# Attention scores and row maxima of a two-layer decoder: each head's matmul on its own 32 partitions instead of on a zero-padded 128-partition copy of the keys

## The diff under test

The matmuls that read `kw` read `kst` directly, on the 32 partitions of their own head, with the same 32 partitions of `qst`; the context keys of the second pass are taken from the 32 rows of `kbd` likewise. The maximum over the context keys stays a 128-partition matmul. `kw`, its memset, its semaphores and the 64 transfers are removed; TensorE waits for the evacuation of `kst` in place of the transfers. The last parameter load is still behind the experts' last tile.

```diff
-KR = 4
-        kw = sb("kw", [128, KR, G, S], F16)
-        kw_in = [sem(f"kw_in{n}") for n in range(KR)]
+        def rows_of(g):
+            return slice(32 * g, 32 * g + 32)
-            def widened(j, tag):
-                uses_before = (B * SL if tag == "e" else 0) + j
-                pe.wait_ge(kw_in[j % KR], 64 * (uses_before // KR + 1))
                     if tag == "e":
-                        widened(j, tag)
+                        ready(("stk", tag, b, s))
                 t = claim(pe, ("mx", tag, j, c, g), MAXR[tag])
-                q = qst[:, b, s, c * 128:(c + 1) * 128]
+                w = slice(c * 128, (c + 1) * 128)
                 if g < 0:
-                    pe.matmul(t.ap[:, 0:G * KC], q, kbd[:, b, s], start=True, stop=True).then_inc(t.filled, 1)
+                    pe.matmul(t.ap[:, 0:G * KC], qst[:, b, s, w], kbd[:, b, s], start=True, stop=True).then_inc(t.filled, 1)
                 else:
-                    pe.matmul(t.ap, q, kw[:, j % KR, g], start=True, stop=True).then_inc(t.filled, 1)
+                    r = rows_of(g)
+                    pe.matmul(t.ap, qst[r, b, s, w], kst[r, b, s], start=True, stop=True).then_inc(t.filled, 1)
...
                     g = 2 * gp + i
-                    keys = kbd[:, b, s, g * KC:(g + 1) * KC] if past else kw[:, j % KR, g, k * 128:(k + 1) * 128]
-                    mm = pe.matmul(t.wide[0:nk, i], keys, qst[:, b, s], start=True, stop=True)
+                    r = rows_of(g)
+                    keys = kbd[r, b, s, g * KC:(g + 1) * KC] if past else kst[r, b, s, k * 128:(k + 1) * 128]
+                    mm = pe.matmul(t.wide[0:nk, i], keys, qst[r, b, s], start=True, stop=True)
...
             def ret_scores(j, g):
-                keys = kw[:, j % KR, g]
+                keys, q = kst[rows_of(g), b, s], qst[rows_of(g), b, s]
-                    mm = pe.matmul(t.ap[:, w], keys[:, w], qst[:, b, s, w], start=True, stop=True)
+                    mm = pe.matmul(t.ap[:, w], keys[:, w], q[:, w], start=True, stop=True)
...
-            p.memset(kw[:, :, :, :].rearrange("p r g k -> p (r g k)").bitcast(F32), 0.0).then_inc(presets, 1)
...
-                    for g in range(G):
-                        r = slice(32 * g, 32 * g + 32)
-                        sp.dma_start(kw[r, j % KR, g], kst[r, b, s]).then_inc(kw_in[j % KR], 16)
```

More of the change, by code:

```diff
@@ L745, in ret_scores @@
                     w = slice(c * 128, (c + 1) * 128)
-                    mm = pe.matmul(t.ap[:, w], keys[:, w], qst[:, b, s, w], start=True, stop=True)
+                    mm = pe.matmul(t.ap[:, w], keys[:, w], q[:, w], start=True, stop=True)
                 mm.then_inc(t.filled, 1)
                 t = claim(pe, ("of", j, g), (0, 1))
-                pe.matmul(t.wide[:, 0, 0:384], keys[:, 0:128], qst[:, b, s, 128:512], start=True, stop=True)
-                pe.matmul(t.wide[:, 0, 384:512], keys[:, 256:384], qst[:, b, s, 384:512], start=True, stop=True)
-                pe.matmul(t.wide[:, 1, 0:256], keys[:, 128:256], qst[:, b, s, 256:512], start=True,
+                pe.matmul(t.wide[:, 0, 0:384], keys[:, 0:128], q[:, 128:512], start=True, stop=True)
+                pe.matmul(t.wide[:, 0, 384:512], keys[:, 256:384], q[:, 384:512], start=True, stop=True)
+                pe.matmul(t.wide[:, 1, 0:256], keys[:, 128:256], q[:, 256:512], start=True,
                           stop=True).then_inc(t.filled, 1)
@@ L791, in retention @@
                     if g == 0:
-                        widened(j, "d")
+                        ready(("stk", "d", b, j % SL))
                     ret_scores(j, g)
@@ L1601, in _ @@
             link(p.memset(Mx[:, :, :, :, :].rearrange("p b s c j -> p (b s c j)"), 0.0))
-            link(p.memset(s16, 0.0))
-            p.memset(kw[:, :, :, :].rearrange("p r g k -> p (r g k)").bitcast(F32), 0.0).then_inc(presets, 1)
+            p.memset(s16, 0.0).then_inc(presets, 1)
             pool.wait_ge(par_in[1], 16)
@@ L1652, in _ @@
                 load_chunk(n)
[L1653 to L1669, removed]
-                    for g in range(G):
-                        r = slice(32 * g, 32 * g + 32)
-                        sp.dma_start(kw[r, j % KR, g], kst[r, b, s]).then_inc(kw_in[j % KR], 16)
-                    last_scores.append(tiles[("of", j, G - 1) if tag == "d" else ("sc", tag, j, NC - 1, 1)])
+            t = tiles[("y", 2, B - 1)]
+            sp.wait_ge(t.filled, t.nth)
+            load_chunk(len(CHUNKS) - 1)
             for b in range(B):
```

## What the kernel has to compute

```python
x = x + _L0_attn_ref(_layernorm(x), ...)              # l = 0, one head
x = x + _L0_xattn_ref(_layernorm(x), ctx_1024, ...)   # l = 1, tag "b": 16 heads, 77 context keys
x = x + _L0_ffn_ref(_layernorm(x), ...)               # l = 2, 8 experts, top 2
x = x + _L1_attn_ref(_layernorm(x), ...)              # l = 3, tag "d": retention, 16 heads, 512 keys
x = x + _L1_xattn_ref(_layernorm(x), ctx_1024, ctx_1024, _lenS2, ...)  # l = 4, tag "e": 16 heads, 77 + 512 keys
x = x + _L1_ffn_ref(_layernorm(x), ...)

# tag "e":  k, v = [past (77), new (512)]
scores = einsum('bhqd,bhkd->bhqk', qh, kh) / sqrt(8)
attn = softmax(where(key_valid, scores, -1e30), axis=-1)
out = einsum('bhqk,bhkd->bhqd', attn, vh)
# tag "d":
qk = einsum('bhqd,bhkd->bhqk', qr, kr) * mask         # causal decay mask
out = einsum('bhqk,bhkd->bhqd', qk / clip(sum(abs(qk)), 1, 50000), vr)
```

## Baseline

| | |
|---|---|
| time, median of 3 runs | 501.08 us (495.54 to 501.85) |
| span of the profiled execution | 499.0 us |
| TensorE matmul busy | 414.0 us (83%) |
| VectorE busy | 305.8 us (61%) |
| ScalarE busy | 238.5 us (48%) |
| GpSimd busy | 41.6 us (8%) |
| chain that ended last, by engine | PE 40%, DVE 13%, ACT 5%, issue 4% |

### Profiler output for the unedited kernel

One profiled execution on the slowest core, in us unless ns is written; L12 is line 12 of the kernel. 1 busy time (PEld: TensorE's weight loads), 2 busy tenths in 40 slices (PEclk: granted clock), 3 DMA queues, 4 the chain that ended last, 5 costly groups with the idle time before them and its releaser, 6 DMA issues.

```text
span 499.0 us, 7311 instructions
## 1 busy us (share of the span) xinstructions
PE 414.0 (83%) x2796; PEld 218.2 (44%) x2796; DVE 305.8 (61%) x696; ACT 238.5 (48%) x344; POOL 41.6 (8%) x51
## 2 busy tenths in 40 slices
PE   0777568769989999799988788868999999979747
PEld 0464422333767766655555344422333334222326
DVE  5376454634684562636358457599779998854255
ACT  1233226543324345334653462354666655748835
POOL 9402200010000100100001100012000000100020
PEclk9998958986999999979999799988999999989969
DMA  7600000000000001200100010000000000000001
GB/s 263 260 1 1 0 1 0 2 0 1 1 1 0 1 1 43 74 1 1 34 12 3 0 33 1 12 1 0 12 12 11 2 11 1 0 1 1 2 0 42
DMA packets 6823, 10.53 MB, mean 21 GB/s; under 512 B 1515, under 2 KB 5765, under 8 KB 6405
## 3 DMA queue, kind: packets, MB, share of 16 engines
q1 hardware_dynamic: 6789, 10.07, 6.0%
HBM read 7.45 MB, written 0.52 MB: 16 GB/s over the span
## 4 chain that ended last, share of the span: by engine, by line
PE 40%; DVE 13%; ACT 5%; issue 4%; POOLq 0%; POOL 0%; DVEq 0%; ACTq 0%
PE one L489 7%; PE pair L469 5%; DVE Mn L937 4%; PE one L460 3%; PE one L764 3%; PE one L387 3%; DVE big L1236 2%; PE one L766 2%; ACT PT L1337 2%; PE one L706 1%; PE one L458 1%; PE one L777 1%; PE one L403 1%; PE one L392 1%; PE one L780 1%
## 5 line engine op out<-in xcount | busy, mean ns | idle before, releaser
L1359 ACT ACTIVATE big<-pair 128x1024 f32<-128x1024 f32 (+1 forms) x96 | 95.9, 1022 | 65.1 <-PE pair L469 64.4
L937 DVE TENSOR_REDUCE Mn<-one 128x1 f32<-128x512 f32 x128 | 80.8, 684 | 9.3 <-PE one L460 9.2
L489 PE MATMUL one<-big,vst 128*32 128x512 f32 (+1 forms) x384 | 54.6, 643 | 2.6 <-ACT PT L1337 2.0
L460 PE MATMUL one<-kw,qst 128*128 128x512 f16 x128 | 43.2, 392 | 8.8 <-DVE Mn L937 8.7
L1545 ACT ACTIVATE big<-big 128x512 f32<-128x512 f32 x32 | 20.2, 630 | 48.2 <-DVE big L1236 45.1
L469 PE MATMUL pair<-qst,kw 128*128 128x512 f16 x128 | 38.9, 392 | 0.7 <-DVE qst L949 0.6
L1236 DVE TENSOR_TENSOR big<-one,params 128x512 f32<-128x512 f32 x32 | 21.8, 684 | 25.5 <-PE one L746 25.4
L706 PEld LDWEIGHTS one<-params,big 128*128 128x128 f32 x256 | 30.6, 192 | 4.6 <-issue 4.3
L706 PE MATMUL one<-params,big 128*128 128x128 f32 x256 | 31.0, 275 | 0.0
L387 PE MATMUL one<-xnT,params 128*128 128x512 f32 x48 | 29.2, 728 | 1.6 <-ACT xnT L1337 1.6
L1587 POOL TENSOR_SCALAR veps<-mv 128x4 f32<-128x4 f32 x12 | 3.1, 262 | 299.0 <-DVE mv L887 299.0
(11 more groups left out here) (283 smaller groups left out, 759.4 us busy)
## 6 DMA issues: line engine op xcount, KB each, us to landing
kw<-kst SPq DMA_DIRECT2D x64, 32.0 KB, 1.9
params<-par_dram SPq DMA_DIRECT2D x1, 1408.0 KB, 13.7
params<-par_dram SPq DMA_DIRECT2D x1, 1116.0 KB, 9.4
params<-par_dram SPq DMA_DIRECT2D x1, 1024.0 KB, 11.0
params<-par_dram SPq DMA_DIRECT2D x1, 904.0 KB, 4.6
halves<-half_dram SPq DMA_DIRECT2D x1, 800.0 KB, 7.0
params<-par_dram SPq DMA_DIRECT2D x1, 526.0 KB, 14.3
X<-x_dram SPq DMA_DIRECT2D x2, 256.0 KB, 3.7
```

The costliest lines, as they stand in the source:

```text
L460: pe.matmul(t.ap, q, kw[:, j % KR, g], start=True, stop=True).then_inc(t.filled, 1)
L489: mm = pe.matmul(t.ap[32 * g:32 * g + 32], window(vst[0:nk, b, k], 4 * g + s), big[0:nk, 2 * buf + g % 2], start=first, stop=last)
L937: v.tensor_reduce(dst, src, AX.X, ALU.max).then_inc(t.drained, 1)
L1359: a.activation(big[0:nk, 2 * buf:2 * buf + 2], t.wide[0:nk], ACT.Exp, scale=SCALE).then_inc(t.drained, 1)
```

## Expected

It took TensorE as the fullest engine in "e", VectorE close behind, and ScalarE next from 440 to 470 us. Sum: 501 - 13 + 3 = 491, with 490 us predicted as likeliest, range 478 to 502.

## On the chip

Run time went up by 6.0%.

The changed kernel takes 529.65 us (median of 4 runs, 523.99 to 530.52) against 500.07 us for the kernel before in the same comparison: ratio 1.0595, 95% interval 1.0528 to 1.0661. The change made it slower by 6%.

A forecast was written before the change was run, and what follows sets the result against it.

The forecast's parts named there:

- 13 us of TensorE time recovered: Of 33 us removed from TensorE, 7 us from 330 to 440, 3 us from 440 to 470, 3 to 4 us elsewhere.
- The rival: In part of "e", 32-row matmuls count a quarter or leave gaps, lowering the clock: about 512 us; chance of slower 0.12.
- its own 14 us: In "e", float32 value matmuls of 1.07 us per key tile doubled in a third of 40 key tiles: 14 us more.
- The step on removed work: Overlapping heads free 20 us in score tiles and 13 us in maximum matmuls; most of these 33 us meets another engine.
- half of VectorE's idle time over 110 us: In "e", 330 to 440 us, VectorE has 14.7 us of slack, of which half, 7 us, is counted as gain.
- The step on retention and transfers: Retention works on one head's rows at a time, gaining about nothing; removing transfers, which ran ahead, gains under 1 us.
- The charge of 3 us for changes of form: Context maxima stay on all 128 rows, so the array changes form more often: 3 us charged against the gain.

## Looking back

### Why the prediction was wrong

It forecast 490 us, faster; the kernel got slower, 529.65 us against 500.07 (ratio 1.0595, 1.0528 to 1.0661). The forecast added up 13 us of TensorE time recovered and 3 us charged for changes of the array's form. The step that failed is that this sum takes the granted clock as it was: it has no term for it, and the clock cost more than everything in the sum.

**Main cause: TensorE's clock.** In these kernels matmuls on 32 rows keep the granted clock up much less than the same matmuls on 128 rows do, even when 96 of the 128 rows of keys hold only zeros. The mean granted clock fell from 0.930 to 0.832, and everything TensorE does in those stretches pays for it, the untouched float32 value matmuls above all (1.94 us per key tile instead of 1.07). All that was lost lies in stages with a lower clock, and the two spans differ by 28.0 us: 7.6 us up to the end of the experts (the clock in the context block "b" fell from 0.97 to 0.54), 5.7 us in retention (0.94 to 0.87), 15.8 us in block "e" up to its last maximum (0.97 to 0.76); the rest of "e" gives 1.1 us back. That it is mainly the number of rows and not the engine's busy time was shown from both sides. With all heads on one and the same 32 partitions, so that nothing overlaps, TensorE was busy for 50 us on end at a clock of 0.50, and the kernel's fastest run took 556.74 us at a mean clock of 0.812; on 64 rows in the same way the fastest took 526.70 us at 0.893, where the kernel before has 0.928 to 0.945 in all the runs made beside them. With 128 rows and half the columns TensorE was busy only 81% of "e" up to the last maximum at 0.93, where the changed kernel has 87% at 0.76, and the kernel took 497 us. And with one useless 128-row matmul added to each of the 96 score tiles the changed kernel became faster, 521.5 us. The removed transfers are not the cause: "b" has none in either kernel and lost its clock, and the kernel with the added matmuls has none in "e" and got most of it back (0.90).

The Trainium skill, in "TensorE: Matmul & The Clock Gate", Part 1, says that the hardware sets the clock "based on how busy the PE has been recently". Here a TensorE with no pause at all was held at half clock, so in this case "busy" cannot mean how much of the time alone: how many rows of the array work goes into it.

**The rival was named, with too little weight and too small.** The prediction gave this way (32-row matmuls count as a quarter, the clock falls in part of "e") 512 us, and slower a chance of 0.12. It let only the value matmuls slow down, by 1.07 us in a third of the 40 key tiles. They measured 0.87 us more, but the whole tile pays 1.64 us (2.94 to 4.58), as scores and maxima slow down too and VectorE starts later. The third was about right: a mean of 0.76 over 135 us is some 65 us at the low level, or 14 key tiles of 4.58 us (an estimate from these numbers). The rival also left out "b" and retention, 13.3 us of the 28. And its 512 us do not follow from its own 14 us: on top of 501 they make 515, on top of the forecast 491 they make 505.

**The step on removed work: the mechanism was right, the worth was not.** The forecast let two heads on separate rows of the array stream at once, and they do: the four score matmuls of two tiles lie within 0.40 us at the high clock, where two took 0.59 before. The Trainium skill, in "TensorEngine Tiling (Array Packing)", Key Properties, says that different tiles can execute matmuls in parallel and that a change of tiling mode drains the engine. The traces agree with the first, and fit the second with 0.10 us more at each change of form; that it is a drain they do not show. But the sum counted 13 us as recovered, 10 of them in "e", the larger part as half of VectorE's idle time over 110 us. With 128 rows and half the columns, which takes about as much from TensorE in "e" and leaves the clock nearly up, the kernel gained 0.7% (0.9879 to 0.9973), some 4 us. Ten key tiles at a full clock went from 32.4 to 29.7 us and stopped there because VectorE was busy 29.11 us of them; before the change it was busy 30.05 of 32.4 already, beside TensorE's 31.61. The idle time summed over 110 us hid how little of it lay in those steps. In the changed kernel even a key tile at a full clock gained only about 0.1 us (3.06 to 2.94).

**The step on retention and transfers.** "Retention gains about nothing" missed that it has 32-row matmuls too: its stage takes 5.7 us more at the lower clock, 3.6 of them where the first 32-row maxima of "e" already stand between its own. What the removal of the transfers is worth, forecast at under 1 us, no run shows by itself.

**The charge of 3 us for changes of form.** It was a side term of about the right size: with only the maxima of "e" on 32 rows the kernel took 505.6 us (ratio 1.0149), and a key tile at a full clock 3.15 us instead of about 3.06, some 4 us over 40 key tiles as an estimate.

What stays open: how scores, maxima and retention combine. In "e" up to its last maximum scores alone cost nothing and maxima alone 3.6 us, all three together 15.8 us. With the scores alone on 32 rows three runs took 508 to 510 us and one 500.51, so whether they cost anything by themselves is open as well. Retention alone on 32 rows was not tried.

### What to carry to other kernels

Before a matmul is cut from 128 rows to the 32 it needs, ask what holds the clock up around it: where such matmuls are a good part of TensorE's work, zero rows may be worth more than they cost, and the price is paid by the large matmuls beside them. Read the granted clock by stretch in both profiles first, as a busy share hides it (a slower engine looks busier). And price time taken from one engine in the steps of the loop, by the next engine's work in those same steps, rather than by its slack over a whole stage.

### What the runs showed of the hardware

- Granted clock by rows, nothing overlapping (mean over the kernel, all runs): 0.758 to 0.812 with 32 rows, 0.857 to 0.893 with 64, 0.928 to 0.945 with the 128 of before, 96 of whose key rows hold only zeros.
- The low clock can hold while TensorE never pauses: 50 us on end at 0.50, busy 50.00 us, with 32 rows. On 64 rows the same stage was at 0.53 from 360 to 380 us and at 1.00 from 390 to 450.
- Four 32-row matmuls of 512 columns on different rows lie within 0.40 us, hardly more than one alone (0.39); a change between 32 and 128 rows costs about 0.10 us.
